# A decoder layer in which q and k are transposed as fp32 and split on the way out of PSUM, and two norms and a copy move from VectorE to ScalarE

## The chip, the cores and the metric

The kernel runs on one core of one Trainium2 chip. The metric is the time of one execution in microseconds (us) of device time; the times given are medians over runs. Engines are called by their names in the profile: PE (TensorE matmuls), PEld (its weight loads), DVE (VectorE), ACT (ScalarE), POOL (GpSimd) and SP (SyncE, which only issues DMAs here).

## What is computed

A decoder layer on x of 16 batch items x 256 tokens x 256 channels, in three parts, each added to x:

```
x = x + attn(layernorm(x))        # 16 heads of 16; q, k = rope(elu(.) + 1); softmax(q k^T / 4) v; plus a 3-tap conv of v
x = x + xattn(ctx, layernorm(x))  # q from layernorm(x), k and v from ctx (256 x 512 per item); masked softmax
x = x + ffn(layernorm(x))         # one shared SwiGLU expert + 64 routed ones, the best 8 of 64 gates per token
# routing, in the reference:
gates = softmax(x3 @ wg.T); w, idx = top_k(gates, 8); w = w / max(sum(w), eps)
```

Dividing the gates by the softmax's sum changes neither which eight are largest nor the ratio of one to the sum of the eight.

## The kernel before

The program has three blocks, with a barrier between them: attention and routing; the shared expert; the 64 routed experts.

**The attention block.** Its work is 32 items: items 0 to 15 are the self-attention of the 16 batch items, items 16 to 31 their cross-attention. Each item has 16 heads, so the block is a row of 512 heads. One loop index `n` runs over heads on every engine, and each engine goes through the same `n` with its own instructions, in order. Every kind of work is placed by a lag: `at(n, lag, first, last)` gives the item i for which n = 16 i + lag. A lag of -20 is "20 heads before head 0 of the item". The lags are a table written by hand (`HI_AT`, `REST_AT`, `TURN_AT`, `R_NORM` and so on); the engines wait for each other by semaphores.

For each head PE computes scores (`score`, L479), DVE finds the row maximum with a reduction over 128x512 (`find_max`, L787), and 17 heads later PE computes the scores again with the maximum folded in (`score_again`, L516), ACT exponentiates them (`again`, L657) and PE multiplies by the values (`sum_values`, L528). `score` of head n waits for `find_max` of head n-2, and `score_again` for the exponential two heads earlier, since each has two PSUM banks.

For scores of nearly fp32 accuracy q and k are taken as the sum of three bf16 parts (high, middle, low). Before the change, an item's q and k are split first: ACT writes the high part (`split_hi`, L673), POOL the remainder (L1034), DVE casts the middle part (L939), POOL writes the low part (L1038). Then PE transposes the three bf16 parts, 8 transposes of 128x128 each (`turn_part`, L507), into PSUM bank `XB`, and ACT copies each to `stg` (`stage`, L663), from where DMAs take it through DRAM into the layout that the scores want.

Self-attention items also need, ahead of their heads, a norm, the projections to q, k, v (PE, L549 and L551), elu and rope (DVE, POOL) and the convolution's taps (DVE L944, L948). Cross-attention items need a norm (`norm`, DVE L796, `xn<-X`), and the copy of the context's value half into `va` (`value`, DVE L817). After an item's cross-attention comes its routing on DVE (`route`): a norm into `row` (L796, `row<-X`), the softmax's division (L845, L847), the top eight (`max`, `match_replace`), weights (L857 to L865), slot numbers (L868 to L878), and five small instructions that write slot and token numbers as integers (L882 to L887). POOL then writes each token's number to DRAM with 8 indirect DMAs per 128 tokens (`scatter`, L350). The second 128 tokens of every item are scattered in the next block.

**The other blocks.** The shared expert runs on PE over 8 chunks of 512 tokens; POOL does the late scatters meanwhile. Each routed expert gathers its tokens by indirect DMA, multiplies, and adds its result to the output in DRAM.

## Time and profile before

| | |
|---|---|
| median of 3 runs | 1817.84 us (1816.52 to 1818.05) |
| the profiled execution, its time | 1822.22 us |
| its span, first to last instruction | 1820.5 us |
| busy share of the span | PE 88%, DVE 53%, ACT 40%, POOL 53% |
| mean granted TensorE clock | 0.946 |

The span is what the views of the trace add up to; 1.7 us of the execution's time lies outside it. The busy shares are means over three blocks with different limits, so they are to be read stage by stage.

### The profile page before, as it was taken

The numbers are of one execution on the slowest core, as the hardware profiler recorded it, in microseconds if no ns is written. First come the engines' busy times: TensorE is split into PE (matmuls) and PEld (weight loads), VectorE is DVE, ScalarE is ACT, GpSimd is POOL, SyncE is SP. The second block draws the span as 40 slices with busy tenths as digits, with TensorE's granted clock in tenths as the row PEclk, the third lists the DMA queues.
The fourth block names the chain that finished last, engine by engine and source line by source line (L and its number), as shares of the span: only waits on it lengthen the run. The fifth ranks groups of instructions, "written<-read, shape, count | busy, mean of one in ns | idle before, by whom it ended". The sixth has DMA issues, their size and how long they took to land. (4 is left out here: it accounts for less than half of the span.)

```text
span 1820.5 us, 34982 instructions
## 1 busy us (share of the span) xinstructions
PE 1601.0 (88%) x12306; PEld 1269.6 (70%) x12306; DVE 957.4 (53%) x2176; ACT 723.9 (40%) x1355; POOL 961.0 (53%) x1206
## 2 busy tenths in 40 slices
PE   4799999988877777776699987999999999999997
PEld 2355555554444444443588877999999999999997
DVE  5799999887888898886543331111121111112111
ACT  2477777766655555554233321111111111111111
POOL 5676666653355565555777742444444434444443
PEclk9899999999988888888799998999999999999999
DMA  6333333336545444342221115777777777777774
GB/s 180 97 111 100 106 106 107 106 118 187 150 126 123 124 145 125 111 116 64 78 47 47 28 32 177 244 242 244 250 264 258 243 238 244 248 251 260 252 243 131
DMA packets 107992, 287.75 MB, mean 158 GB/s; under 512 B 28356, under 2 KB 84868, under 8 KB 93412
## 3 DMA queue, kind: packets, MB, share of 16 engines
q1 hardware_dynamic: 81252, 262.51, 43.1%
q0 software_dynamic: 26624, 23.76, 7.9%
q8 instruction: 64, 1.05, 0.3%
q14 instruction: 52, 0.43, 0.1%
HBM read 234.90 MB, written 49.82 MB: 156 GB/s over the span
## 5 line engine op out<-in xcount | busy, mean ns | idle before, releaser
L657 ACT ACTIVATE ex<-bank 128x512 f32<-128x512 f32 x512 | 301.3, 597 | 234.7 <-PE bank L516 231.1
L1451 DVE TENSOR_TENSOR gTe<-bank,sge 128x480 f32<-128x480 f32 x128 | 84.1, 657 | 585.2 <-ACT sge L1427 585.2
L1339 POOL DMA_INDIRECT out<-yse,idx x128 | 184.9, 1445 | 377.4 <-DVE yse L1442 316.0
L787 DVE TENSOR_REDUCE nm<-bank 128x2 f32<-128x512 f32 x512 | 343.9, 683 | 65.9 <-PE bank L479 64.3
L479 PE MATMUL bank<-kT,qT 99*128 99x256 bf16 x1024 | 209.8, 288 | 111.9 <-DVE nm L787 103.0
L479 PEld LDWEIGHTS bank<-kT,qT 99*128 99x128 bf16 x1024 | 76.9, 100 | 267.6 <-DVE nm L787 151.7
L1382 PE MATMUL bank<-xgT,ew 128*128 128x160 f32 x1536 | 224.9, 304 | 15.5 <-DMA ew<-in_ew 14.7
L1427 ACT ACTIVATE sge<-bank 128x480 f32<-128x480 f32 x128 | 73.1, 571 | 404.3 <-PE bank L1382 404.3
L1382 PEld LDWEIGHTS bank<-xgT,ew 128*128 128x128 f32 x1536 | 214.3, 193 | 20.7 <-issue 18.9
L1382 PE MATMUL bank<-xgT,arena 128*128 128x160 f32 x1536 | 220.3, 300 | 2.4 <-DMA arena<-in_ew 1.9
L1382 PEld LDWEIGHTS bank<-xgT,arena 128*128 128x128 f32 x1536 | 211.0, 190 | 4.6 <-issue 3.9
L516 PE MATMUL bank<-qT,kT 102*128 102x256 bf16 x1024 | 207.3, 286 | 1.8 <-ACT ex L657 1.8
L528 PE MATMUL bank<-ex,va 128*32 128x256 f32 x2048 | 176.8, 417 | 0.8 <-ACT ex L657 0.8
L350 POOL DMA_INDIRECT slot_tok<-late_row,late_now x128 | 132.5, 1035 | 50.1 <-issue 35.8
L350 POOL DMA_INDIRECT slot_tok<-stok,sidx x128 | 130.5, 1019 | 45.1 <-issue 34.2
L1325 POOL DMA_INDIRECT xg<-rows,idx x128 | 119.6, 934 | 55.7 <-issue 38.7
L1157 PE MATMUL bank<-xs,w1s 128*128 128x512 f32 x576 | 134.7, 395 | 13.0 <-DVE w1s L1228 13.0
L1157 PEld LDWEIGHTS bank<-xs,w1s 128*128 128x128 f32 x576 | 109.4, 191 | 35.8 <-issue 13.1
L516 PEld LDWEIGHTS bank<-qT,kT 102*128 102x128 bf16 x1024 | 103.5, 103 | 22.8 <-ACT ex L657 3.7
L987 POOL TENSOR_TENSOR nmr<-nm 128x16 f32<-128x16 f32 x64 | 19.3, 302 | 184.2 <-DVE nm L787 184.2
L1396 PE MATMUL bank<-gTe,ew 128*128 128x160 f32 x768 | 110.9, 301 | 0.0
L1396 PE MATMUL bank<-gTe,arena 128*128 128x160 f32 x768 | 110.9, 301 | 0.0
(168 smaller groups left out, 2466.4 us busy)
## 6 DMA issues: line engine op xcount, KB each, us to landing
ew<-in_ew SPq DMA_DIRECT2D x32, 2304.0 KB, 8.9
arena<-in_ew SPq DMA_DIRECT2D x32, 2304.0 KB, 8.8
stk<-stg SPq DMA_DIRECT2D x96, 256.0 KB
qT<-stk SPq DMA_DIRECT2D x96, 256.0 KB
kT<-stk SPq DMA_DIRECT2D x96, 256.0 KB
cx<-in_ctx SPq DMA_DIRECT2D x16, 512.0 KB, 3.9
rows<-row SPq DMA_DIRECT2D x16, 320.0 KB, 2.6
xt_dram<-xnT SPq DMA_DIRECT2D x16, 256.0 KB, 2.9
```

Source lines behind the costliest of these rows:

```text
L350: pl.indirect_dma_start(out=slot_tok, out_offset=bass.IndirectOffsetOnAxis(ap=index, axis=0), in_=token, in_offset=None, bounds_check=SLOT ...
L479: ins = pe.matmul(bank[h % 2][:, tt * N:(tt + 1) * N], qT[i % 3][0:TOP, h, tt * P:(tt + 1) * P], kT[i % 3][0:TOP, h, :], start=True, stop= ...
L516: ins = pe.matmul(bank[2 + h % 2][:, tt * N:(tt + 1) * N], kT[i % 3][0:W, h, tt * P:(tt + 1) * P], qT[i % 3][0:W, h, :], start=True, stop= ...
L528: ins = pe.matmul(ZB[32 * j:32 * j + VW, q % 2 * N:(q % 2 + 1) * N], va[i % VA][:, tt, h, :], ex[:, h % (2 * G), tt * N:(tt + 1) * N], sta ...
L657: a.activation(ex[:, h % (2 * G), :], bank[2 + h % 2][:], ACT.Exp, scale=float(D) ** -0.5)\
L787: v.tensor_reduce(nm[:, :, h], bank[h % 2][:].rearrange("p (t n) -> p t n", t=T), AX, ALU.max, negate=True).then_inc(max_found, 1)
L1157: ins = pe.matmul(bank[2 * (j % 2) + half][:], w1s[a_][:, k, f:f + P], xs[par][b_][:, k, :], start=(k == 0 and n == 0), stop=(k == K2 - 1 ...
L1325: pl.indirect_dma_start(out=xg[k][:, c, :], out_offset=None, in_=rows, in_offset=bass.IndirectOffsetOnAxis(ap=idx[k][:, c:c + 1].bitcast(U ...
L1339: pl.indirect_dma_start(out=y, out_offset=bass.IndirectOffsetOnAxis(ap=idx[k][:, c:c + 1].bitcast(U32), axis=0), in_=yse[par][:, c, :], in ...
L1382: ins = pe.matmul(bank[2 * half + side][:, j * CAP:(j + 1) * CAP], wa[:, k, f:f + P], xgT[par][:, k, :], start=(k == 0), stop=(k == K2 - 1))
L1396: ins = pe.matmul(bank[5 + c][:, 0:CAP], wb[:, j, c * P:(c + 1) * P], gTe[par][:, j * CAP:(j + 1) * CAP], start=(j == 0), stop=(j == FT - 1))
L1451: v.tensor_tensor(gTe[par][:, half * HALF:(half + 1) * HALF], bank[2 * half][:, 0:HALF], sge[half][:], ALU.mult).then_inc(e_gated, 1)
```

## The change

1. **q and k.** PE transposes the unsplit fp32 values, in two halves of four 128x128 transposes (`turn_raw`), into bank XB. ACT copies the high part from there straight into `stg`, DVE subtracts it from the bank to get the remainder, ACT casts the middle part from the remainder, POOL subtracts it for the low part. The tile `parts` and `stage` are gone.
2. **Cross-attention.** The copy of the values and the norm of x are made by ACT. ACT applies a norm as scale and bias, so DVE also writes the negated mean (`minus`) and POOL the product of it and the scale (`shift`).
3. **Routing.** The norm into `row` is made by ACT. The gates stay undivided by the softmax's sum, and the lower bound on the sum of eight goes. One instruction writes all slot numbers of an item into a table, and the token numbers come from a table made once.
4. The convolution's transposed result goes through bank `YB`, and lags move.

```diff
-SCATTER = ADDED + 27
+SCATTER = ADDED + 28
...
-        RN = Steps(sem("route_norm"), "stats0 stats1 aggr0 aggr1 veps xn0 xn1")
-        RD = Steps(sem("route_dve"), "top_logit esum_inv gates top0 top1 "
-                                     "left0 left1 chosen wsum wmax winv wpart weights before0 before1 fits slot "
-                                     "val topv0 topv1 index late_index token late_token next")
+        RN = Steps(sem("route_norm"), "stats0 stats1 aggr0 aggr1 minus veps")
+        RD = Steps(sem("route_dve"), "top_logit top0 top1 "
+                                     "left0 left1 chosen wsum winv wpart weights before0 before1 fits slot "
+                                     "val topv0 topv1 index")
...
+        def raw_block(i, u, j):
 
             if i < B:
-                return r[u]
-            return xn[:] if u else cx[i % 2][:, :, 0:C]
+                return r[u][:, j * P:(j + 1) * P]
+            src = xn[:] if u else cx[i % 2][:, :, 0:C]
+            return src[:, j % T, j // T * P:(j // T + 1) * P]
 
         def part_of(i, u, p):
+
             if i < B:
-                return parts[:, p, u, :, :].rearrange("p s c -> p (s c)")
-            return parts[:, p, :, 1 - u, :]
-
-        def rem_of(i, u):
-            return rem[u][:] if i < B else rem[u][:].rearrange("p (t c) -> p t c", t=T)
+                return stg[:, p, :, :].rearrange("p s (c t n) -> p (s c) t n", c=2, t=T)[:, :, u, :]
+            return stg[:, p, 1 - u, :].rearrange("p (j n) -> p j n", n=P)
+
+        def rem_of(u):
+            return rem[u][:].rearrange("p (j n) -> p j n", n=P)
...
-        HI_AT, REST_AT, MID_AT, LO_AT = (-23, -20), (-20, -19), (-19, -18), (-18, -17)
+        RAW_AT, HI_AT, REST_AT, MID_AT, LO_AT = (-22, -18), (-21, -17), (-20, -16), (-18, -15), (-17, -14)
...
-        TURN_AT = (-18, -16, -14)
-        WRITE_AT, READ_AT = (-16, -14, -12), (-10, -9)
+        WRITE_AT, READ_AT = (-16, -14, -13), (-11, -10)
...
-        LEP_MID, LEP_TAPS, LEP_TURN = -18, (-16, -14, -12, -11), -6
+        LEP_MID, LEP_TAPS, LEP_TURN = -16, (-15, -14, -12, -11), -1
...
-            ADDED + d for d in (1, 2, 3, 5, 10, 11, 13, 14, 15, 17, 18, 22, 23, 25))
+            ADDED + d for d in (1, 2, 3, 5, 11, 12, 14, 15, 16, 18, 19, 23, 24, 26))
...
-                def turn_part(i, p):
-                    eng.wait_ge((hi_made, mid_made, lo_made)[p], 2 * i + 2)
-                    reach(eng, staged, 3 * i + p)
-                    if p == 0:
-                        reach(eng, lep_added, min(i, B))
+                def turn_raw(i, u):
+                    if i < B:
+                        eng.wait_ge(roped, 2 * i + u + 1)
+                    elif u == 0:
+                        eng.wait_ge(in_ctx[i % 2], ctx_count(i - B))
+                    else:
+                        eng.wait_ge(ctx_normed, 2 * (i - B) + 2)
+                    reach(eng, rest_made, 2 * i + u)
+                    if u == 0:
                         reach(eng, sum_used, 2 * (i - 4) + 2)
-                    for side in range(2):
-                        for ct in range(2):
-                            for tt in range(T):
-                                at_ = side * 2 * N + ct * N + tt * P
-                                ins = pe.transpose(xb16[:, at_:at_ + P], parts[:, p, tt, side, ct * P:(ct + 1) * P],
-                                                   identb[:])
+                    for j in range(4):
+                        ins = pe.transpose(XB[:, j * P:(j + 1) * P], raw_block(i, u, j), ident[:])
...
-                def stage(i, p):
-                    eng.wait_ge(turned, 3 * i + p + 1)
-                    reach(eng, stk_st[(i - 1) % 2], 48 * ((i - 1) // 2 + 1))
-                    a.activation(stg[:, :, p, :], xb16.rearrange("p (s n) -> p s n", s=2), ACT.Copy).then_inc(staged, 1)
-
                 def split_hi(i, u):
-                    if i < B:
-                        eng.wait_ge(roped, 2 * i + u + 1)
-                    elif u == 0:
-                        eng.wait_ge(in_ctx[i % 2], ctx_count(i - B))
-                    else:
-                        eng.wait_ge(normed, 2 * i + 2)
-                    reach(eng, turned, 3 * (i - 1) + 1)
-                    a.activation(part_of(i, u, 0), unsplit(i, u), ACT.Copy).then_inc(hi_made, 1)
+                    eng.wait_ge(turned, 2 * i + u + 1)
+                    if u == 0:
+                        reach(eng, stk_st[(i - 1) % 2], 48 * ((i - 1) // 2 + 1))
+                    a.activation(part_of(i, u, 0), XB[:].rearrange("p (j n) -> p j n", n=P), ACT.Copy).then_inc(hi_made, 1)
+
+                def split_mid(i, u):
+                    eng.wait_ge(rest_made, 2 * i + u + 1)
+                    a.activation(part_of(i, u, 1), rem_of(u), ACT.Copy).then_inc(mid_made, 1)
...
+                    if (i := at(n, VALUES - 2, B, ITEMS)) is not None:
+                        eng.wait_ge(in_ctx[i % 2], ctx_count(i - B))
+                        reach(eng, summed, QUARTETS * (i - VA + 1))
+                        a.activation(va[i % VA][:, :, :, 0:D], cx[i % 2][:, :, C:2 * C].rearrange("p t (h d) -> p t h d", d=D),
+                                     ACT.Copy).then_inc(ctx_valued, 1)
+                    if (i := at(n, NORM[1], B, ITEMS)) is not None:
+                        eng.wait_ge(rooted, i + 1)
+                        xn_free(eng, i)
+                        for tt in range(T):
+                            a.activation(placed(xn[:, tt, :]), slots(rows_of(xrow(i - B), tt)), ACT.Identity,
+                                         scale=rstd[:, tt:tt + 1], bias=shift[:, tt:tt + 1]).then_inc(ctx_normed, 1)
+                    if (i := at(n, R_NORM, B, ITEMS)) is not None:
+                        b = i - B
+                        reach(eng, rows_st[b % 2], 16 * (b // 2))
+                        eng.wait_ge(route_rooted, b + 1)
+                        for tt in range(T):
+                            a.activation(row[b % 2][:, tt, 0:C], rows_of(xrow(b), tt), ACT.Identity,
+                                         scale=rstd3[:, tt:tt + 1], bias=shift3[:, tt:tt + 1]).then_inc(row_normed, 1)
...
-                        step(v.reciprocal(ersum[:], esum[:]))
-                        RD.wait(eng, "esum_inv", b)
-                        step(v.tensor_tensor(gates[:], eg[:], ersum[:].unsqueeze(2).to_broadcast([P, T, E]), ALU.mult))
-                        RD.wait(eng, "gates", b)
                         for tt in range(T):
-                            step(v.max(top[:, tt, :], gates[:, tt, :]))
+                            step(v.max(top[:, tt, :], eg[:, tt, :]))
...
-                        step(v.tensor_scalar(sidx[b % 2][:], topv[:, 0, :], -1.0, FAR, ALU.mult, ALU.add))
-                        step(v.tensor_scalar(late_idx[:, b * TOPK:(b + 1) * TOPK], topv[:, 1, :], -1.0, FAR, ALU.mult, ALU.add))
-                        step(v.tensor_copy(stok[b % 2][:], tok_f[:, 0:1]))
-                        step(v.tensor_copy(late_tok[:, b:b + 1], tok_f[:, 1:2]))
-                        RD.wait(eng, "late_token", b)
-                        step(v.tensor_scalar(tok_f[:], tok_f[:], float(N), None, ALU.add))
+                        step(v.tensor_scalar(slot_idx[:, b * T * TOPK:(b + 1) * T * TOPK].rearrange("p (t j) -> p t j", t=T),
+                                             topv[:], -1.0, FAR, ALU.mult, ALU.add))
...
-                    for i, u in split_at(n, MID_AT):
-                        eng.wait_ge(rest_made, 2 * i + u + 1)
-                        reach(eng, turned, 3 * (i - 1) + 2)
-                        v.tensor_copy(part_of(i, u, 1), rem_of(i, u)).then_inc(mid_made, 1)
+                    for i, u in split_at(n, REST_AT):
+                        eng.wait_ge(hi_made, 2 * i + u + 1)
+                        reach(eng, lo_made, 2 * (i - 1) + u + 1)
+                        v.tensor_tensor(rem_of(u), XB[:].rearrange("p (j n) -> p j n", n=P), part_of(i, u, 0), ALU.subtract)\
+                            .then_inc(rest_made, 1)
...
+                            pl.tensor_tensor(shift[:], minus[:], rstd[:], ALU.mult).then_inc(rooted, 1)
...
-                    for i, u in split_at(n, REST_AT):
-                        eng.wait_ge(hi_made, 2 * i + u + 1)
-                        reach(eng, mid_made, 2 * (i - 1) + u + 1)
-                        reach(eng, lo_made, 2 * (i - 1) + u + 1)
-                        pl.tensor_tensor(rem_of(i, u), unsplit(i, u), part_of(i, u, 0), ALU.subtract).then_inc(rest_made, 1)
                     for i, u in split_at(n, LO_AT):
                         eng.wait_ge(mid_made, 2 * i + u + 1)
-                        reach(eng, turned, 3 * (i - 1) + 3)
-                        pl.tensor_tensor(part_of(i, u, 2), rem_of(i, u), part_of(i, u, 1), ALU.subtract).then_inc(lo_made, 1)
+                        pl.tensor_tensor(part_of(i, u, 2), rem_of(u), part_of(i, u, 1), ALU.subtract).then_inc(lo_made, 1)
...
```

In the order of instructions the change stands as follows. The first place is PE in the self-attention stage, in the heads around an item's transposes of values (`vTs`); before, two of the three groups of eight bf16 transposes of `parts` lie there:

```order
L283 MATMUL bank<-ident,vTs 128x128 x4
L479 MATMUL bank<-kT,qT 128x256 x2
L516 MATMUL bank<-qT,kT 128x256 x2
L544 MATMUL bank<-ident,oT 128x128 x4
L479 MATMUL bank<-kT,qT 128x256 x2
L516 MATMUL bank<-qT,kT 128x256 x2
L507 MATMUL bank<-identb,parts 128x128 x8
L528 MATMUL bank<-ex,va 32x256 x4
L479 MATMUL bank<-kT,qT 128x256 x2
L516 MATMUL bank<-qT,kT 128x256 x2
L528 MATMUL bank<-ex,va 32x256 x4
```

After the change, at the same place (`arena` is the tile that holds the roped q and k; line numbers are those of the changed kernel):

```order
L278 MATMUL bank<-ident,vTs 128x128 x4
L474 MATMUL bank<-kT,qT 128x256 x2
L511 MATMUL bank<-qT,kT 128x256 x2
L542 MATMUL bank<-ident,oT 128x128 x4
L474 MATMUL bank<-kT,qT 128x256 x2
L511 MATMUL bank<-qT,kT 128x256 x2
L503 MATMUL bank<-ident,arena 128x128 x4
L526 MATMUL bank<-ex,va 32x256 x4
L474 MATMUL bank<-kT,qT 128x256 x2
L511 MATMUL bank<-qT,kT 128x256 x2
L278 MATMUL bank<-ident,lep 128x128 x4
```

Eight transposes of a bf16 part became four of fp32 values (two such groups in an item instead of three), and the convolution's result (`lep`) moved here.

The second place is DVE in a cross-attention item with routing, from the weights of one item's routing onward. Before:

```order
L865 TENSOR_TENSOR row<-eg,wr 128x2x64
L787 TENSOR_REDUCE nm<-bank 128x2
L817 COPY va<-cx 128x32x16
L787 TENSOR_REDUCE nm<-bank 128x2
L939 CAST parts<-rem 128x2x256
L787 TENSOR_REDUCE nm<-bank 128x2
L906 RECIPROCAL rden<-bank 128x16
L909 TENSOR_TENSOR otmp<-bank,rden 128x256
L939 CAST parts<-rem 128x2x256
L796 TENSOR_SCALAR row<-X,mv,rstd 128x256 x2
L787 TENSOR_REDUCE nm<-bank 128x2
L915 TENSOR_TENSOR X<-X,otmp 128x2x128
```

After:

```order
L857 TENSOR_TENSOR row<-gates,wr 128x2x64
L798 TENSOR_REDUCE nm<-bank 128x2 x2
L893 RECIPROCAL rden<-bank 128x16
L896 TENSOR_TENSOR otmp<-bank,rden 128x256
L798 TENSOR_REDUCE nm<-bank 128x2
L902 TENSOR_TENSOR X<-X,otmp 128x2x128
L798 TENSOR_REDUCE nm<-bank 128x2
L928 TENSOR_TENSOR rem<-bank,stg 128x512
```

The copy into `va`, the two casts and the norm into `row` are gone from between the maxima (L787, now L798); a subtraction from the bank is new.

The third place is ACT in the same kind of item, where that work lands. After the change, from one copy of sums (`oT`) to the next:

```order
L676 ACTIVATE oT<-bank 128x512
L656 ACTIVATE ex<-bank 128x512 x2
L667 ACTIVATE stg<-rem 128x512
L715 ACTIVATE row<-X,shift,rstd 128x256 x2
L656 ACTIVATE ex<-bank 128x512
L663 ACTIVATE stg<-bank 128x512
L656 ACTIVATE ex<-bank 128x512
L708 ACTIVATE xn<-X,shift,rstd 128x256 x2
L656 ACTIVATE ex<-bank 128x512
L667 ACTIVATE stg<-rem 128x512
L656 ACTIVATE ex<-bank 128x512 x3
L676 ACTIVATE oT<-bank 128x512
```

Both norms and both middle casts stand within four heads of each other, each ahead of an exponential.

## Rows read from the trace of the kernel before

**Rows 1.** The page: span, and TensorE's granted clock in 40 slices.
```profile
span 1820.5 us, 34982 instructions
...
PEclk9899999999988888888799998999999999999999
```

**Rows 2.** Busy time by stretch: length, each engine's busy us, clock, DMA.
```profile
105.80:361.80 256.00, 248.89 (x2157) 150.83 (x2156) 236.07 (x447) 193.86 (x331) 170.74 (x276) 1.00 0.36 104
361.80:489.50 127.70, 109.14 (x1018) 61.21 (x1017) 109.46 (x223) 87.14 (x145) 54.62 (x99) 0.94 0.51 153
489.50:790.60 301.10, 229.09 (x1994) 130.65 (x1992) 256.61 (x737) 168.48 (x309) 170.34 (x245) 0.85 0.45 127
790.60:875.70 85.10, 55.52 (x493) 30.91 (x493) 57.01 (x227) 38.55 (x82) 47.44 (x62) 0.83 0.25 74
```

**Rows 3.** The same stretches, DVE's head maxima (L787) alone: count in brackets.
```profile
105.80:361.80 256.00, 119.47 (x176) 1.00 0.36 104
361.80:489.50 127.70, 64.27 (x96) 0.94 0.51 153
489.50:790.60 301.10, 117.31 (x176) 0.85 0.45 127
```

**Rows 4.** Timeline of PE within one self-attention item: start, us, work.
```profile
239.06 0.60 PE L283 MATMUL bank<-ident,vTs 128*128 128x128 f32 x4
239.50 0.38 PE L479 MATMUL bank<-kT,qT 99*128 99x256 bf16 x2
...
243.76 0.38 PE L479 MATMUL bank<-kT,qT 99*128 99x256 bf16 x2 [0.65 <-DVE nm L787]
...
244.19 0.61 PE L507 MATMUL bank<-identb,parts 128*128 128x128 bf16 x8
244.64 1.08 PE L549 MATMUL bank<-arena,xnT 128*128 128x512 f32 x2
```

**Rows 5.** DVE in 105.8 to 361.8: xcount, busy, mean ns, idle before.
```profile
L939 DVE CAST parts<-rem 128x512 bf16<-128x512 f32 x22 | 19.6, 892 | 3.9 <-POOL rem L1034 3.9
...
L918 DVE TENSOR_TENSOR X<-X,bank 128x512 f32<-128x512 f32 x11 | 7.6, 687 | 0.8
```

**Rows 6.** DVE in 489.5 to 790.6, the same columns.
```profile
L787 DVE TENSOR_REDUCE nm<-bank 128x2 f32<-128x512 f32 x176 | 117.3, 682 | 22.5 <-PE bank L479 22.4
L796 DVE TENSOR_SCALAR row<-X,mv,rstd 128x256 f32<-128x256 f32 x22 | 24.6, 1162 | 0.0
L817 DVE COPY va<-cx 128x512 f32<-128x512 f32 x11 | 20.1, 1824 | 0.0
...
L796 DVE TENSOR_SCALAR xn<-X,mv,rstd 128x256 f32<-128x256 f32 x21 | 9.6, 493 | 0.0
...
L939 DVE CAST parts<-rem 128x512 bf16<-128x512 f32 x22 | 9.1, 413 | 0.0
...
L887 DVE TENSOR_SCALAR tok_f<-tok_f 128x2 f32<-128x2 f32 x10 | 3.3, 326 | 0.3
...
L841 DVE TENSOR_REDUCE nml<-bank 128x2 f32<-128x128 f32 x11 | 3.2, 292 | 17.1 <-PE bank L634 17.1
...
L860 DVE TENSOR_SCALAR wsum<-wsum 128x2 f32<-128x2 f32 x11 | 1.8, 168 | 0.4
```

**Rows 7.** PE in 489.5 to 790.6, the same columns.
```profile
L479 PE MATMUL bank<-kT,qT 99*128 99x256 bf16 x353 | 76.1, 301 | 71.8 <-DVE nm L787 67.2 <-issue 2.6 <-DMA kT<-biasT 0.3
```

**Rows 8.** ACT in 489.5 to 790.6, the same columns.
```profile
L657 ACT ACTIVATE ex<-bank 128x512 f32<-128x512 f32 x176 | 102.8, 598 | 125.3 <-PE bank L516 124.2
L663 ACT ACTIVATE stg<-bank 128x1024 bf16<-128x1024 bf16 x34 | 34.7, 1022 | 6.3 <-PE bank L507 6.2
```

**Rows 9.** ACT in 105.8 to 361.8: its only scale-and-bias instruction.
```profile
L720 ACT ACTIVATE lep<-vTs,bl_sb,wl_sb 128x256 f32<-128x256 f32 x22 | 12.0, 604 | 0.0
```

**Rows 10.** Timeline of POOL at the end of the attention block.
```profile
845.09 0.72 POOL L1041 TENSOR_TENSOR rstd<-veps,mhalf 128x2 f32<-128x2 f32 x1 [2.76 <-DVE veps L833]
...
873.09 0.97 POOL L350 DMA_INDIRECT slot_tok<-stok,sidx  x1 [0.30 <-issue]
```

180 lines of the change are left out of this document (85 added, 95 removed).

## The prediction

> **What bounds the kernel now.** I read the page first, for the slices of the clock, then the busy times by stretch, then in each stretch the groups of instructions and the timeline. On the page the TensorE clock is full for the early slices and between 0.8 and 0.9 from the middle of attention on [rows 1]. Only the attention block is touched, so the stretches after 875.7 us stay as they are. The stretches [rows 2], with the count of head maxima in each [rows 3], give the pace by item (16 heads):
>
> - *Self-attention, 105.8 to 361.8:* 176 maxima are 11 items, 256.0 / 11 = 23.3 us each. PE is busy 248.9 of 256.0 us at full clock and is the bound. It idles 0.65 us once in an item, waiting for a head maximum [rows 4]. DVE is at 92%.
> - *Between, 361.8 to 489.5:* 96 maxima, 127.7 / 6 = 21.3 us an item. Neither engine is full: DVE 86%, PE 85% at a mean clock of 0.94.
> - *Cross-attention with routing, 489.5 to 790.6:* 301.1 / 11 = 27.4 us an item. DVE is busy 256.6 / 11 = 23.3 us of it and idles 4.0, of which (22.5 + 17.1) / 11 = 3.6 us is for PE [rows 6]. PE waits 67.2 / 11 = 6.1 us an item for maxima [rows 7] and runs at a mean clock of 0.85. So DVE bounds it: PE waits for DVE, its clock falls from 2.4 to 1.2 GHz in part of each item, after such waits, and then DVE waits for PE at some places. ACT is at 56%, POOL at 57%.
> - *The end, 790.6 to 875.7:* from 845.1 us on POOL issues scatters nearly without a gap to 873.1 + 1.0 [rows 10]; they end the block, not DVE.
>
> **The change, stretch by stretch.**
>
> *PE, self-attention.* Eight bf16 transposes take the sequencer 244.64 - 244.19 = 0.45 us, four fp32 ones 239.50 - 239.06 = 0.44 us [rows 4]. Three groups of the first go (1.35 us), two of the second come (0.88): 0.5 us less. The cost of an fp32 transpose thus has a row, and it is twice a bf16 one, not more. By the Trainium skill (FP8 and Floating Point Precision, TensorE Precision Notes) true fp32 takes four passes through the array. By that rule eight fp32 transposes would take 8 x 4 x 0.056 = 1.8 us, 0.45 more than now, and the stretch would come out 5 us longer instead of shorter; the row of the transposes of `vTs` contradicts it here.
>
> *DVE, self-attention.* The two casts to the middle part cost 0.89 us each on the mean in this stretch and only 0.41 in the later one [rows 5, 6]: here some are held up. They are replaced by two subtractions that read PSUM; the nearest row, an addition from a bank on 128x512, is 0.69 us [rows 5]. That is 0.4 us less an item, and the 3.9 / 11 = 0.35 us wait for POOL's remainder goes, for POOL no longer makes it. The wait of 0.65 us on PE stands where DVE is late in its item; with DVE earlier by 0.75 us most of it should go. Bounds per item: 0.5 (PE's work alone) to 1.15 (all of the wait too), less than nothing only if a new wait comes. I take 1.1, as the cast before that wait is just what changes: 11 items, **12 us** (range 5 to 13).
>
> *DVE, cross-attention with routing.* Gone per item [rows 6]: the norm into `row` 24.6 / 11 = 2.24; the copy into `va` 20.1 / 11 = 1.83; the norm of x 0.91 (21 instructions, 9.6 us); two casts 0.83; the token counter's update 0.33, the gates' division at no more than that, and five small ones (reciprocal, bound, slot and token numbers) at 0.17 each: 7.3 us in all. Added: two subtractions at 0.69 and two negated means at 0.17: 1.7. Net 5.6; I take 5.2, because small instructions start before the one ahead has ended, so their durations overstate them. DVE's work falls from 23.3 to 18.1 us. With the idle time it has now, 4.0, an item takes 22.1.
>
> *ACT, cross-attention.* Three copies to `stg` go, 3 x 1.02 = 3.07 us [rows 8]. The high part costs the same as before; two middle casts and the value copy come at about 0.6 each, the duration of a 128x512 exponential [rows 8], and four norm instructions on 128x256, whose nearest row is the scale-and-bias of the convolution at 0.60 [rows 9]: 1.8 + 2.4 = 4.2 us. ACT's load goes from 168.5 / 11 = 15.3 to 16.5 us of some 22: it isn't the bound on the mean. But the four norms and both middle casts stand in four heads, ahead of exponentials: about 4 x 0.6 + 4 x 0.6 + 3 x 0.6 = 6.6 us of ACT for four heads, against some 5.5 at the new pace. PE's `score_again` waits there for exponentials, then `score` behind it, then DVE. I take 0.8 us an item for it. The new period is 22.9 us, the gain 4.5 an item, **50 us** in 11 items. Bounds: DVE idles no more than now and ACT costs nothing, 5.3 us an item (58); PE's half-clock stretches, now hidden under the norm and copy on DVE, come to light and DVE idles 2 us more, 2.5 (28). By the Trainium skill (ScalarE: Activation LUTs, Rules for kernel authors) additions and multiplications belong on VectorE, which is up to three times as fast. The rows say 1.16 us for a norm on DVE beside this POOL load against 0.60 for the like on ACT; by the rule the norms should stay, and 3.1 of the 7.3 us removed would be no gain.
>
> *Between.* Value copy and norm of x go, the split costs 0.5 more, a negated mean 0.17: about 2.0 us less DVE at the prices above. PE is as busy as DVE there, so I count two thirds: 1.3 x 6 = **8 us** (3 to 12).
>
> *The end.* Two routings before 845.1 us lose 2.24 of norm and about 1.1 of small work each: **5 us** (2 to 7). Behind that mark the same scatters follow one another, only placed a head later, and the POOL queue hides what DVE saves. If POOL were not there, up to 2 us more would show.
>
> *The start.* The first item's chain from rope to the DMAs loses three groups of transposes and three copies of 1.02 in a row, and gains nothing like it; some of that is hidden behind projections of the next item on PE. **3 us** (0 to 6).
>
> *POOL and SP.* POOL loses two subtractions an item and gains two small products. The DMAs are as many, and are issued on the same queue at lags -16, -14, -13 instead of -16, -14, -12, the reads a head earlier; ten heads remain until the scores need them.
>
> Sum: 12 + 50 + 8 + 5 + 3 = 78 us. The profiled execution took 1822.2 us, so 1744 for its like; it stands 4.4 us above the median of the runs, 1817.8, so the median after should be **1740 us**.
>
> **The rivals.**
>
> 1. *PE's clock recovers.* If PE idles less behind DVE, its stretches at 1.2 GHz vanish in the routed stretch (mean clock from 0.85 towards 1.00), DVE's waits for PE fall from 3.6 to perhaps 2 us, and an item takes 18.1 + 2.4 + 0.8 = 21.3: 18 us more gained, **1722 us**. For it: PE's waits are 6.1 us an item and much of the reason goes. Against: DVE stays the longest of the engines at 18.1 us an item, and the routing's steps still come in one burst, behind which PE waits.
> 2. *ACT takes over the place of DVE.* In the routed stretch the middle casts also wait for DVE's remainder, with exponentials queued behind them, and each norm pair for POOL's product behind scatters of 1.0 us. If these cost 3 us an item instead of 0.8, 24 us of the gain goes: **1764 us**; with the same in the stretch between, 1775. For it: ACT is in order, and PE has just two banks of exponentials. Against: ACT idles 125.3 / 11 = 11.4 us an item for PE today.
> 3. *Slower.* The split is now one chain through bank XB: PE, ACT, DVE, then PE again for the second half. Each of ACT's two middle casts and two high copies, and PE's second transpose, waits in order for an engine that may be late, with all heads queued behind. To eat 78 us over 32 items x 4 hand-overs they need 0.6 us each; above that the kernel is slower: at 1.0 us, 128 - 78 = 50 us over, **1868 us**. For it: the hand-overs from high part to remainder are one head apart. Against: `score` ties PE to within two heads of DVE, and each hand-over has one or two heads, 1.4 us or more.
> 4. *Nothing changes:* DVE's work goes but PE at half clock fills the time. 1818 us.
>
> **How the numbers follow.** The forecast, with gains inside its bounds (1718 to 1768 for the median), has 0.60; the clock's recovery 0.14; ACT as bound 0.16; slower 0.06; no change 0.04. The forecast's terms at their ends give 38 to 96 us less, and they seldom all lie at one end. The range 1712 to 1776 takes in the first rival's time and the second's, and leaves out about 0.2: the last two cases, and larger deviations of the first three on both sides. A measurement of this kernel tells 0.2% (3.6 us) from no change. Faster by more 0.91, within it 0.03, slower by more 0.06.
>
> **What would show each step.** In the profile after: a self-attention item at 22.2 us and PE still busy over 95% there; 16 transposes fewer in it, 0.44 to 0.5 us per group of four; the new subtraction at 0.69; a routed item at about 22.9 us with DVE busy 18 and ACT 16.5; norms on ACT at 0.6 each; the half clock still there, but in fewer slices; the scatters' tail the same 29 us from its first to its last. Wrong it would be if ACT's exponentials wait for DVE's remainder in the list of waits, if the score matmuls wait for ACT, or if DVE idles more than 5 us an item for PE.

## The result, and the profile after

The changed kernel takes **1701.2 us** (median of 4 runs, 1698.85 to 1701.65) against 1817.2 us for the kernel before on the same chip: ratio **0.936 [0.934, 0.938]**. Forecast were 1740 us and a range of 1712 to 1776; the kernel is faster than that range allows. The gain is 116 us where 78 were forecast. In the experiments below, one run of e10 (7662 us) and one of e17 (2031 us) lie far above their other three and are left out of their medians. The page of the profiled execution: in before eight slices in a row have the granted clock at 8 tenths and the next one at 7 [rows 1]; here most slices of cross-attention are at 9:

```profile
span 1699.5 us, 33490 instructions
...
PEclk9899999999998999988999979999999999999999
```

The busy times by stretch, in the columns of [rows 2]. A stretch ends at the head maximum that begins the same item as in [rows 2 and 3]; the last two are the shared expert and the 64 experts:

```profile
92.80:332.80 240.00, 240.00 (x1981) 144.48 (x1980) 229.51 (x447) 177.62 (x320) 150.12 (x253) 1.00 0.38 111
332.80:447.90 115.10, 102.00 (x920) 56.89 (x919) 96.25 (x212) 85.93 (x156) 38.84 (x90) 0.96 0.57 168
447.90:691.00 243.10, 200.02 (x1812) 114.93 (x1811) 206.85 (x626) 174.29 (x330) 140.83 (x241) 0.94 0.59 156
691.00:771.40 80.40, 52.60 (x496) 30.39 (x493) 52.33 (x191) 40.57 (x81) 49.61 (x69) 0.85 0.28 84
771.40:987.10 215.70, 203.87 (x1152) 179.96 (x1152) 92.23 (x144) 67.16 (x105) 149.23 (x168) 0.97 0.17 46
987.10:1699.50 712.40, 682.50 (x5120) 676.32 (x5120) 134.19 (x256) 126.11 (x320) 304.27 (x256) 0.98 0.74 242
```

Set against the stretches of before (us), with the term that the forecast gave each. The span before is that of its profiled execution, which stands 4.4 us above the median of its runs, so the gain is 121 us here and 116 by the medians:

| stretch | before | after | gain | forecast |
|---|---|---|---|---|
| start, to item 2 | 105.8 | 92.8 | 13.0 | 3 |
| self-attention, 11 items | 256.1 | 240.0 | 16.1 | 12 |
| between, 6 items | 127.7 | 115.1 | 12.6 | 8 |
| routed, 11 items | 301.1 | 243.0 | 58.1 | 50 |
| end of attention | 85.2 | 80.4 | 4.8 | 5 |
| shared expert | 216.7 | 215.7 | 1.0 | 0 |
| 64 experts | 728.0 | 712.4 | 15.6 | 0 |
| span | 1820.5 | 1699.5 | 121.0 | 78 |

In self-attention PE is now busy without a gap, 21.8 us an item. In the routed stretch VectorE is busy 206.9 / 11 = 18.8 us an item (18.1 forecast) and idles 3.3. Its groups there, in the columns of [rows 6]. Both norms and the value copy are gone, and the wait of the routing maximum for PE (`nml`) has fallen from 17.1 to 5.6 us:

```profile
L798 DVE TENSOR_REDUCE nm<-bank 128x2 f32<-128x512 f32 x177 | 118.2, 684 | 26.8 <-PE bank L474 25.9 <-issue 0.2
...
L928 DVE TENSOR_TENSOR rem<-bank,stg 128x512 f32<-128x512 f32 x23 | 15.6, 679 | 0.0
...
L839 DVE TENSOR_REDUCE nml<-bank 128x2 f32<-128x128 f32 x11 | 3.2, 292 | 5.6 <-PE bank L633 5.6
```

PE in the same stretch [rows 7]: it waits 27.8 us for maxima instead of 67.2, and 11.2 us for DMAs, where it waited 0.3 before.

```profile
L474 PE MATMUL bank<-kT,qT 99*128 99x256 bf16 x352 | 71.9, 287 | 35.6 <-DVE nm L798 27.8 <-DMA kT<-biasT 6.1
L511 PE MATMUL bank<-qT,kT 102*128 102x256 bf16 x353 | 71.8, 286 | 7.5 <-DMA qT<-nmT 5.1 <-ACT ex L656 2.4
```

ScalarE there [rows 8]. Each of its new instructions is at the 0.6 us expected, but the norm of x at 0.82:

```profile
L656 ACT ACTIVATE ex<-bank 128x512 f32<-128x512 f32 x176 | 103.0, 599 | 65.9 <-PE bank L511 63.5 <-issue 0.5
L708 ACT ACTIVATE xn<-X,shift,rstd 128x256 f32<-128x256 f32 x22 | 16.9, 819 | 0.0
...
L715 ACT ACTIVATE row<-X,shift,rstd 128x256 f32<-128x256 f32 x22 | 11.9, 590 | 0.0
L702 ACT ACTIVATE va<-cx 128x512 f32<-128x512 f32 x11 | 7.1, 646 | 0.0
```

### The profile page after: what moved, and what is told of

Its sections match the earlier page's. It is cut to its first block and busy times, and to the rows that moved or that the text cites. A ratio compares the mean times of both kernels' runs of the same rounds, so it can differ in the third digit from the quotient of the medians.

```text
span 1699.5 us, 33490 instructions
## 1 busy us (share of the span) xinstructions
PE 1541.8 (91%) x11794; PEld 1237.1 (73%) x11794; DVE 878.2 (52%) x2015; ACT 707.8 (42%) x1371; POOL 886.8 (52%) x1175
## 5 line engine op out<-in xcount | busy, mean ns | idle before, releaser
L798 DVE TENSOR_REDUCE nm<-bank 128x2 f32<-128x512 f32 x512 | 343.3, 683 | 63.1 <-PE bank L474 61.4
L1332 POOL DMA_INDIRECT out<-yse,idx x128 | 184.8, 1444 | 361.8 <-DVE yse L1435 323.7
L474 PE MATMUL bank<-kT,qT 99*128 99x256 bf16 x1024 | 205.0, 283 | 54.6 <-DVE nm L798 39.8
L511 PE MATMUL bank<-qT,kT 102*128 102x256 bf16 x1024 | 202.2, 279 | 11.9 <-DMA qT<-nmT 7.4
L526 PE MATMUL bank<-ex,va 128*32 128x256 f32 x2048 | 170.9, 402 | 0.6 <-ACT ex L656 0.6
L346 POOL DMA_INDIRECT slot_tok<-tokens,slot_idx x128 | 128.1, 1001 | 55.1 <-issue 41.8
L1026 POOL TENSOR_TENSOR stg<-rem,stg 128x512 bf16<-128x512 f32 x64 | 75.7, 1183 | 96.5 <-ACT stg L667 96.2
L511 PEld LDWEIGHTS bank<-qT,kT 102*128 102x128 bf16 x1024 | 100.1, 100 | 35.0 <-ACT ex L656 9.7
```

The costliest lines, as they stand in the source:

```text
L346: pl.indirect_dma_start(out=slot_tok, out_offset=bass.IndirectOffsetOnAxis(ap=index, axis=0), in_=token, in_offset=None, bounds_check=SLOT ...
L474: ins = pe.matmul(bank[h % 2][:, tt * N:(tt + 1) * N], qT[i % 3][0:TOP, h, tt * P:(tt + 1) * P], kT[i % 3][0:TOP, h, :], start=True, stop= ...
L511: ins = pe.matmul(bank[2 + h % 2][:, tt * N:(tt + 1) * N], kT[i % 3][0:W, h, tt * P:(tt + 1) * P], qT[i % 3][0:W, h, :], start=True, stop= ...
L526: ins = pe.matmul(ZB[32 * j:32 * j + VW, q % 2 * N:(q % 2 + 1) * N], va[i % VA][:, tt, h, :], ex[:, h % (2 * G), tt * N:(tt + 1) * N], sta ...
L798: v.tensor_reduce(nm[:, :, h], bank[h % 2][:].rearrange("p (t n) -> p t n", t=T), AX, ALU.max, negate=True).then_inc(max_found, 1)
L1332: pl.indirect_dma_start(out=y, out_offset=bass.IndirectOffsetOnAxis(ap=idx[k][:, c:c + 1].bitcast(U32), axis=0), in_=yse[par][:, c, :], in ...
```

## The experiments

Part 1 is the split (transposes in fp32, three parts from PSUM, with its new places in the order), part 2 the value copy and norms on ScalarE, part 3 the tables and unnormalised gates. DVE in the table is VectorE. All times are medians; "ratio" is to the runs of the kernel before on the same chip, with its 95% interval. The experiments ran on five chips, on which the medians of before lie between 1816.0 and 1820.6 us, so small differences are read from the ratios. The columns of stretches come from the one profiled execution of each, cut as in the table above.

| kernel | us | ratio | self item | routed item | experts |
|---|---|---|---|---|---|
| before | 1817.2 | 1 | 23.28 | 27.4 | 728.0 |
| e1 before, buffers moved | 1819.3 | 1.000 [0.998, 1.002] | 23.28 | 27.7 | 726.9 |
| e8 before, tables | 1815.9 | 0.999 [0.997, 1.001] | 23.28 | 27.4 | 727.3 |
| e9 before, remainder on DVE | 1830.4 | 1.006 [1.004, 1.009] | 23.26 | 28.2 | 731.0 |
| e5 before, norm and copy moved | 1805.6 | 0.993 [0.991, 0.996] | 23.28 | 25.8 | 726.2 |
| e13 before, routing later | 1788.6 | 0.984 [0.981, 0.987] | 23.28 | 25.0 | 729.5 |
| e14 before, e5 and e13 | 1789.0 | 0.985 [0.982, 0.988] | 23.28 | 24.8 | 727.8 |
| e3 part 1 alone | 1730.9 | 0.950 [0.947, 0.954] | 21.82 | 24.3 | 712.7 |
| e10 e3, spare subtractions | 1742.6 | 0.958 [0.953, 0.962] | 21.89 | 25.4 | 714.0 |
| e6 e3, norm a place later | 1726.6 | 0.953 [0.947, 0.959] | 21.82 | 23.8 | 713.5 |
| e4 part 2 undone | 1726.8 | 0.949 [0.945, 0.952] | 21.82 | 24.0 | 714.2 |
| e17 after, routing earlier | 1719.9 | 0.945 [0.942, 0.949] | 21.82 | 23.7 | 715.3 |
| after | 1701.2 | 0.936 [0.934, 0.938] | 21.82 | 22.1 | 712.4 |
| e2 after, buffers moved | 1697.8 | 0.933 [0.929, 0.937] | 21.82 | 22.0 | 712.0 |
| e18 after, reads later | 1695.2 | 0.933 [0.928, 0.938] | 21.82 | 21.5 | 712.4 |
| e16 after, tensor more | 1699.4 | 0.935 [0.932, 0.938] | 21.82 | 21.8 | 712.2 |
| e12 after, 256 matmuls more | 1701.3 | 0.936 [0.932, 0.940] | 21.82 | 21.6 | 717.8 |
| e7 after, 512 matmuls more | 1715.8 | 0.944 [0.940, 0.947] | 21.82 | 22.0 | 724.5 |
| e11 the same behind the experts | 1708.3 | 0.940 [0.934, 0.945] | 21.82 | 21.5 | 725.7 |
| e15 after, 512 DVE copies more | 1718.8 | 0.945 [0.942, 0.949] | 21.82 | 21.6 | 715.4 |

Kernels whose routed stretch is the same code (after, e2, e7, e11, e12, e15, e16) give 21.5 to 22.1 us an item, so a difference of under 0.6 in that column is not one. The stretch between scatters too: 121.6 to 127.7 us in before, e1 and e8, 110.0 to 115.1 in the seven.

**Is it where the buffers lie? (e1, e2)** One unused tile ahead of the others, 448 bytes in before and 64 in after:

```diff
+        pad = sb("pad", [P, 112])      # e1, in before
+        pad = sb("pad", [P, 16])       # e2, in after
```

> The kernel before with one unused tile of 448 bytes a partition put ahead of arena, so that arena and the first expert buffer start at multiples of 512 bytes as they do after the change (59392 and 81920) and not 64 bytes past one (58944 and 81472). Everything else is as before. Theory A, addresses: the 15.5 us that the expert block lost (728.0 to 712.5) come from where the expert weights land; the block then takes about 712 here, the attention block stays at 875.7, and the median is near 1802. Theory B, the expert block's gain comes from something else that the change brought (shorter program, another phase of its DMAs): the block stays at 728, the median at 1817.

> The changed kernel with an unused tile of 64 bytes a partition ahead of arena, so that both buffers start 64 bytes past a multiple of 512, as before the change. Theory A, addresses: the expert block goes back to about 728 us, weight loads from 8.1 to 8.5 us, median near 1717. Theory B: the block stays at 712 and the median at 1701.

Each stays with its own kernel in the experts and in self-attention, and within 4 us in every other stretch; theory B holds in both. Addresses in SBUF, as far as these two shifts move them, explain neither the experts nor the routed item.

**What does each part give? (e3, e4)** In e4 the value copy and the four norms stand on VectorE again; in e3 the gates' division, the bound, and the separate slot and token copies too (its scatters still read the tables).

```diff
-                            a.activation(row[b % 2][:, tt, 0:C], rows_of(xrow(b), tt), ACT.Identity,
-                                         scale=rstd3[:, tt:tt + 1], bias=shift3[:, tt:tt + 1]).then_inc(row_normed, 1)
+                        ln_norm([rows_of(xr, tt) for tt in range(T)], mv3, rstd3, [rw[:, tt, 0:C] for tt in range(T)],
+                                row_normed)
...
+                        step(v.reciprocal(ersum[:], esum[:]))
+                        step(v.tensor_tensor(even[:], eg[:], ersum[:].unsqueeze(2).to_broadcast([P, T, E]), ALU.mult))
```

> The changed kernel with the norms and the value copy back on VectorE (at their lags) and the routing's removed VectorE instructions put back (division of the gates, lower bound, five small writes); what stays of the change is part 1, the split of q and k, and the new lags. The theory of my prediction: self-attention keeps 21.8 us an item and the fill its 92.8 us; a routed item goes to about 26.8 (only two casts for two subtractions there, minus a little PE work and the stage copies): 301 - 243 = 58 us of the routed stretch nearly all come back, in all about 1701 + 50 + 8 + 4 = 1763. Rival: the split itself gives the routed stretch much of its gain, by fewer transposes and no third hand-over, and the item goes to 25 or less: 1743 or less.

> The changed kernel with only part 2 undone: norm of x, norm into row and value copy of cross-attention back on VectorE. By the prices of the prediction this puts 2.24 + 0.91 + 1.83 - 0.2 us of VectorE an item back: a routed item 22.1 + 4.3 to 4.8 = 26.6 at most, the stretch between up to 2 us an item more: 1701 + 45 + 10 + 4 = 1760. Rival, the clock: if the gain came from PE no longer falling to 1.2 GHz, the mean granted clock of the routed stretch falls from 0.94 back to 0.85 with it. If ScalarE's load in part 2 had cost something (0.8 us an item in my sum), the time put back is less, about 3.8 an item and 1748.

Both runs miss what was expected of them (1763 and 1760): e3 falls in its rival's range. Part 1 alone gives 90 us (1820.6 on that chip to 1730.9); part 3 gives four more, which the intervals don't tell from none, and part 2 the remaining 26 to 29 (1726.8 to 1701.2, or to the 1697.8 of e2 on the same chip). In the routed item part 1 gives 3.1 us (27.4 to 24.3) and parts 2 and 3 only 2.2. The forecast had it the other way: the removed work of parts 2 and 3 carried nearly all of the 4.5. The next runs ask what in part 1 shortens a stretch in which it adds work to the bounding engine.

**Is VectorE held up by GpSimd? (e5, e6, e9, e10)** The mean of 1162 ns for the norm into `row` [rows 6] hides two kinds. VectorE around one pair in before, and GpSimd in the same time:

```profile
568.13 0.42 DVE L939 CAST parts<-rem 128x512 bf16<-128x512 f32 x1
568.47 2.31 DVE L796 TENSOR_SCALAR row<-X,mv,rstd 128x256 f32<-128x256 f32 x2
570.69 0.68 DVE L787 TENSOR_REDUCE nm<-bank 128x2 f32<-128x512 f32 x1
```
```profile
568.38 1.03 POOL L350 DMA_INDIRECT slot_tok<-stok,sidx  x1 [0.15 <-issue]
569.44 1.17 POOL L1038 TENSOR_TENSOR parts<-rem,parts 128x512 bf16<-128x512 f32 x1
```

The first norm of the pair takes 0.41 us. The second begins at 568.8, under a scatter of GpSimd. Undisturbed it would end at 569.2; it lasts 1.98 us and ends at 570.78, 0.17 us behind GpSimd's subtraction of the lowest part. By the records that subtraction begins only at 569.44, so what holds the norm from 569.2 until then isn't shown; the profile's times on GpSimd are rough. A scatter alone does not do it in e3, where the pair takes 0.85 us in all:

```profile
588.60 0.85 DVE L796 TENSOR_SCALAR row<-X,mv,rstd 128x256 f32<-128x256 f32 x2
588.34 0.99 POOL L352 DMA_INDIRECT slot_tok<-tokens,slot_idx  x1 [0.17 <-issue]
```

Where such a norm begins 0.16 us into a subtraction and no scatter stands ahead (486.0 us in before), it lasts 1.25 us and ends 0.15 us behind it. A *hold* is here what an instruction of VectorE takes beyond the shortest of its kind, where that is over 0.15 us. Holds are 33.8 us in the routed stretch of before, 16.7 in the norm into `row` and 15.6 in the value copy; in e3 they are 6.7 and in after 3.0. e5 moves just these two in before:

```diff
-            ADDED + d for d in (1, 2, 3, 5, 10, 11, 13, 14, 15, 17, 18, 22, 23, 25))
+            ADDED + d for d in (1, 2, 3, 8, 10, 11, 13, 14, 15, 17, 18, 22, 23, 25))
-                    if (i := at(n, VALUES, 0, ITEMS)) is not None:
+                    if (i := at(n, VALUES, 0, B)) is not None or (i := at(n, VALUES - 2, B, ITEMS)) is not None:
```

> The kernel before, with the routed row norm 3 places later and cross-attention's value copy 2 places earlier in the order, nothing else. Theory collision (a VectorE instruction that works in SBUF alone and meets GpSimd's subtraction is held until that ends: in the trace of before 1.99 us for the second row norm and 1.89 for the value copy, where undisturbed ones take 0.41): both fall to 0.4 to 0.5 us, 2.9 us an item leave VectorE, the routed item falls from 27.4 to 24.5-25.2 us and the kernel by 25 to 32 us, to 1787-1795; the other stretches stay. Rival (the gain of part 1 in the routed stretch comes from its own work, fewer transposes and no staging): 0 to 8 us.

VectorE's groups in the routed stretch of e5, in the columns of [rows 6]:

```profile
L915 DVE TENSOR_TENSOR X<-X,otmp 128x256 f32<-128x256 f32 x22 | 24.0, 1090 | 0.0
L939 DVE CAST parts<-rem 128x512 bf16<-128x512 f32 x22 | 18.1, 822 | 0.0
...
L796 DVE TENSOR_SCALAR row<-X,mv,rstd 128x256 f32<-128x256 f32 x22 | 8.0, 405 | 0.0
L817 DVE COPY va<-cx 128x512 f32<-128x512 f32 x11 | 4.8, 434 | 0.0
```

The two are at 0.41 and 0.43 us, as expected, but GpSimd's subtractions now hold the attention's addition into `X` (1.09 us instead of 0.41) and the casts (0.82 instead of 0.41). Holds are still 24.7 us, 9.1 less than in before, and the kernel gained 12 us and not 25 to 32. VectorE's idle time fell too, from 44.5 to 34.5 us in the stretch, so not all of the 12 us are holds. Moving an instruction out of the way hands the hold to the next.

e9 takes the first subtraction of the split off GpSimd instead, and e10 puts two such on it in part 1 alone:

```diff
-                        pl.tensor_tensor(rem_of(i, u), unsplit(i, u), part_of(i, u, 0), ALU.subtract).then_inc(rest_made, 1)
+                        v.tensor_tensor(rem_of(i, u), unsplit(i, u), part_of(i, u, 0), ALU.subtract).then_inc(rest_made, 1)
```
```diff
+                    for i, u in split_at(n, (-20, -19)):
+                        reach(eng, spare_made, 2 * i + u - 1)
+                        pl.tensor_tensor(spare[u][:], idle[:], idle[:], ALU.subtract).then_inc(spare_made, 1)
```

> The kernel before, with the split's first subtraction on VectorE in place of GpSimd, at the same places of the order: 2 GpSimd subtractions of 1.17 us an item fewer, two SBUF subtractions on VectorE of 0.5 to 0.7 more. TensorE's transposes and ScalarE's staging copies stay. Theory collision (part 1's gain in the routed stretch is GpSimd leaving VectorE alone): the value copy falls from 1.82 to 0.42 us, VectorE is held less elsewhere too, the routed item falls by 1 to 2 us to 25.4-26.4, the kernel by 10 to 22 us. Rival (transposes and staging gave it): VectorE has 1.1 us an item more to do, the routed item grows to 28-28.5, the kernel is 5 to 12 us slower.

> Part 1 alone (parts 2 and 3 undone in the kernel after), with two 128x512 subtractions an item more on GpSimd, at the places that the first subtraction of the split has in before; their result is not used. Theory collision: the value copy on VectorE is held again, 0.42 us to 1.5-1.9, the routed item grows from 24.3 to 25.3-26.5, the kernel from 1731 to 1742-1755. Rival: GpSimd is at 57% and takes them in its idle time, 1729 to 1735.

In e9 the value copy comes nearly free (0.60 us, undisturbed 0.42), and the norm stays held, since the other subtraction is still there:

```profile
L796 DVE TENSOR_SCALAR row<-X,mv,rstd 128x256 f32<-128x256 f32 x22 | 24.7, 1164 | 0.0
...
L940 DVE TENSOR_TENSOR rem<-xn,parts 128x512 f32<-128x512 f32 x11 | 7.4, 677 | 0.0
...
L817 DVE COPY va<-cx 128x512 f32<-128x512 f32 x11 | 6.6, 597 | 0.0
L841 DVE TENSOR_REDUCE nml<-bank 128x2 f32<-128x128 f32 x11 | 3.2, 292 | 17.1 <-PE bank L634 17.1
```

VectorE got 13.5 us of holds less and 14.8 us of subtractions more, and the kernel is 10 us slower, as the rival had it: taking this subtraction off GpSimd is not the source of part 1's gain. In e10 the holds grow from 6.7 to 19.4 us, the item by 1.05 us and the kernel by 12 us: here a hold costs about what it lasts. It didn't fall where I put it down: the value copy is at 0.75 us, the larger part went to `wsum` (0.87 us instead of 0.17) and `val`:

```profile
L855 DVE TENSOR_SCALAR wsum<-wsum 128x2 f32<-128x2 f32 x11 | 9.6, 871 | 0.4
```

e6, which was to bring a hold back:

```diff
-            ADDED + d for d in (1, 2, 3, 5, 11, 12, 14, 15, 16, 18, 19, 23, 24, 26))
+            ADDED + d for d in (1, 2, 3, 6, 11, 12, 14, 15, 16, 18, 19, 23, 24, 26))
```

> Part 1 alone (parts 2 and 3 undone in the kernel after), with the routed row norm one place later, where GpSimd's last subtraction of the split now stands. Theory collision: the second or first row norm of an item goes from 0.45 us to 1.5-2.0, the routed item from 24.3 to 25.3-25.9 and the kernel from 1731 to 1742-1748. Rival: 1729 to 1733.

It went the other way, 4 us faster (within its interval, nothing): the holds stayed at 6.8 us. The head number alone doesn't say who meets whom; with queues that run apart by up to a head, only a trace does.

**The places of the routing (e13, e14, e17).** In part 1 the routing steps from the turn on, and the scatters, stand one head later. e13 does this in before and nothing else; e17 undoes it in after:

```diff
-SCATTER = ADDED + 27
+SCATTER = ADDED + 28
-            ADDED + d for d in (1, 2, 3, 5, 10, 11, 13, 14, 15, 17, 18, 22, 23, 25))
+            ADDED + d for d in (1, 2, 3, 5, 11, 12, 14, 15, 16, 18, 19, 23, 24, 26))
```

> The kernel before with the routing's places from its turn on, and the scatters, one head later, as in after; nothing else. Theory places: VectorE's wait for the routing logits falls from 17.1 us in 11 items to 5 to 7, the routed item from 27.4 to 26.2-26.8, the kernel by 6 to 13 us. Rival (the waits follow from TensorE's work and clock, and only move): 0 to 3 us, and the time is idle at another instruction.

> The kernel before with e13's places and with the row norm and the value copy moved as in e5: no work removed or added. If the two add up: routed item 24.7 to 25.2 us (e5 gave 1.6 of the 27.4), kernel 1785 to 1796. If they take from one another, 1797 to 1805.

> The kernel after with the routing from its turn on, and the scatters, one head earlier, at the places of before; nothing else. Theory places (TensorE then has the turn of the sums, the sums of values and the logits in one head, and VectorE waits behind): the wait for the routing logits grows from 0.5 to 1.5 us an item, the routed item from 22.1 (21.5 to 22.1 in the runs with the same code there) to 23.0-24.3, the kernel from 1700 to 1710-1724. Rival (VectorE's slack in after covers it): 1697 to 1704.

This is the main piece. **No work removed, two lines of constants raised by one: 29 us** in before, over twice what I expected, and 19 us in after, as expected. PE in before, where the routing logits (L634) come:

```profile
580.11 0.38 PE L516 MATMUL bank<-qT,kT 102*128 102x256 bf16 x2
580.33 0.60 PE L544 MATMUL bank<-ident,oT 128*128 128x128 f32 x4
580.86 0.64 PE L528 MATMUL bank<-ex,va 128*32 128x256 f32 x8
581.43 1.10 PE L634 MATMUL bank<-wg_sb,xnT 128*128 128x64 f32 x8
582.37 0.38 PE L479 MATMUL bank<-kT,qT 99*128 99x256 bf16 x2
```

The turn of the sums, a quartet's values and the logits stand in one head. From 580.33 to 582.37 PE makes no scores, VectorE runs out of maxima and idles 1.56 us. In e13 scores come between them, and VectorE idles 0.51. PE there, and then the routing maximum of VectorE in before and in e13:

```profile
565.91 0.60 PE L544 MATMUL bank<-ident,oT 128*128 128x128 f32 x4
566.44 0.64 PE L528 MATMUL bank<-ex,va 128*32 128x256 f32 x8
567.01 0.39 PE L479 MATMUL bank<-kT,qT 99*128 99x256 bf16 x2
567.24 0.38 PE L516 MATMUL bank<-qT,kT 102*128 102x256 bf16 x2
567.56 0.64 PE L528 MATMUL bank<-ex,va 128*32 128x256 f32 x8
568.12 1.11 PE L634 MATMUL bank<-wg_sb,xnT 128*128 128x64 f32 x8
```
```profile
582.57 0.29 DVE L841 TENSOR_REDUCE nml<-bank 128x2 f32<-128x128 f32 x1 [1.56 <-PE bank L634]
569.27 0.29 DVE L841 TENSOR_REDUCE nml<-bank 128x2 f32<-128x128 f32 x1 [0.51 <-PE bank L634]
```

The whole routed stretch, e13 and then e17, in the columns of [rows 2]:

```profile
485.20:759.80 274.60, 219.97 (x1979) 128.36 (x1977) 252.17 (x731) 165.10 (x307) 168.61 (x243) 0.84 0.51 139
```
```profile
444.10:704.90 260.80, 212.36 (x1820) 121.36 (x1817) 210.95 (x633) 177.58 (x333) 143.53 (x243) 0.89 0.53 147
```

VectorE's idle time goes from 44.5 us in before [rows 2] to 274.6 - 252.2 = 22.4 in e13, at a clock of 0.84 (0.85 in before): the wait for the logits falls from 17.1 to 5.6, that for scores from 22.4 to 10.3. That is 22.1 of the 26.5 us by which the stretch is shorter; the other 4.4 are less busy time, for the holds changed as well (33.8 to 27.8). e17 brings back both the 17.1 and the stacked order, and 49.9 us of idle time against 36.3 in after. Moved with the logits are the routing's other steps and the scatters; the rows point to the logits, but they weren't moved alone, so that it is they is argued and not shown. e14 falls in the interval that I gave for gains that add up, but only since e13 gave more than expected: beside e13 it is the same time, and e5's move adds nothing (holds are 27.8 us in e13 and 23.7 in e14).

**The experts (e7, e8, e11, e12, e15, e16).** Their code and data are the same, and yet each of before's kin takes 726 to 731 us and each of after's 712 to 715. What PE waits for there, the weights, in before and after (us in total, times, longest):

```profile
PE bank L1382 <- DMA ew<-in_ew: 14.7, 19, 2.8
PE bank L1382 <- DMA arena<-in_ew: 1.9, 3, 1.4
```
```profile
PE bank L1375 <- DMA ew<-in_ew: 5.4, 9, 1.7
PE bank L1375 <- DMA arena<-in_ew: 1.1, 1, 1.1
```

A load of 2304 KB takes 8.53 us from issue to its last packet in before (mean of 63) and 8.12 in after. The median packet is the same, 686 ns; the slowest hundredth is at 2.04 us and at 1.79. The runs:

```diff
+                for _ in range(512):            # e7, e11; 256 in e12
+                    pe.matmul(bank[0][0:16, 0:16], identb[:, 0:16], identb[:, 0:16])
+                for j in range(512):            # e15
+                    v.tensor_copy(spare[:, j:j + 1], identb[:, 0:1])
+    room = nc.dram_tensor("room", (P, 256), F32, kind="Internal").ap()      # e16
```

> The kernel after with 512 matmuls of 16x16 behind TensorE's last routing work, in the wait for the last scatters, so that TensorE's program is as long as in before when it comes to the expert block. Theory program length (the expert block depends on where its instructions stand): expert block 725 to 730 us instead of 712. Rivals (tables, or what else the change touches): 711 to 715. The stretch from the last item to the shared block grows by 0 to 10 us in any case.

> The kernel before with slot numbers and token numbers in one table each, as in after, and nothing else. Theory tables: expert block 711 to 715 us instead of 728. Rivals: 725 to 730. Everything else within 1 us of before.

> The kernel after with 256 matmuls of 16x16 behind TensorE's last routing work. If the length counts by steps or by alignment, the expert block is 712 or 724 us; if it counts in proportion, 718.

> The kernel after with the same 512 matmuls of 16x16, but behind TensorE's last work of the expert block. Theory place (what counts is how many instructions stand ahead of the expert block): the weight loads take 8.12 us on the mean as in after, the time is that of after plus 20 to 30 us for the matmuls themselves at the end. Rival (the length of the whole program counts, for where the tensors lie): 8.4 us, and 12 us more on top.

> The kernel after with 512 copies of one column behind VectorE's last routing work, in the wait for the last scatters, and a tile for them. If the length of any engine's program counts: weight loads of the expert block 8.3 us on the mean instead of 8.12, the block 717 to 724. If only TensorE's program counts: 8.12 and 711 to 715.

> The kernel after with one tensor of 128 KB more in the device's memory, written once by one DMA of 64 KB at the end of attention. If it is where the tensors lie: the weight loads change, 8.3 to 8.5 us on the mean. If it is the instructions: 8.12, expert block 711 to 715, kernel 1698 to 1704.

In e7, 512 matmuls ahead of the shared expert, PE waits for weights as in before:

```profile
PE bank L1379 <- DMA ew<-in_ew: 14.8, 17, 2.2
PE bank L1379 <- DMA arena<-in_ew: 1.3, 1, 1.3
```

In e15, 512 VectorE copies at the same point (that lengthen the end of attention by 25 us):

```profile
PE bank L1378 <- DMA ew<-in_ew: 8.2, 11, 1.9
PE bank L1378 <- DMA arena<-in_ew: 0.4, 1, 0.4
```

| | after | e16 | e15 | e12 (256) | e7 (512) | e11 (512 behind) | e8 | before |
|---|---|---|---|---|---|---|---|---|
| mean load, us | 8.12 | 8.13 | 8.17 | 8.31 | 8.39 | 8.37 | 8.48 | 8.53 |
| PE waits for weights, us | 6.5 | 5.5 | 8.6 | 10.5 | 16.1 | 13.1 | 16.6 | 16.6 |

The change took 12306 - 11794 = 512 matmuls out of PE's program, and putting as many back brings most of the 15.6 us back, and half as many about a third (717.8, as a cost in proportion would have it). The loads are as long with the matmuls ahead of the experts and behind them. In e11 part of the 725.7 is the matmuls themselves: PE's last work for an expert begins 9.4 us later in the block than in after, and 12.1 later in e7. The median of e12 doesn't show its 5.4 us: its routed stretch was among the shorter ones of that code. It isn't the tables (e8) nor where a tensor of the device's memory lies (e16), and VectorE's program counts little or nothing (e15, 8.17 us between the two values expected). So the weight loads grow with the number of instructions in TensorE's program, in this kernel some 0.25 us a load for 512 matmuls. That accounts for about 12 of the 15.6 us; the rest is open. By which path it works no run shows. The fetching of the program is the obvious thought: the two queues that carry instructions move 1.48 MB in the whole span of before and 1.37 in that of after. But in the expert block itself the larger of them moves 8 packets (0.13 MB) in before, after and e7 alike, and 12 in e11, and the mechanism stays open.

**A faster one? (e18)** The reads of the stacked parts one head later, so that SyncE issues the rows of maxima ahead of them:

```diff
-        WRITE_AT, READ_AT = (-16, -14, -13), (-11, -10)
+        WRITE_AT, READ_AT = (-16, -14, -13), (-10, -9)
```

> The kernel after with the reads of the stacked parts one head later, at before's places. SyncE issues seven reads in 4.7 us, ahead of the rows of transposed maxima for which TensorE waits 5.1 us in the routed stretch; behind them, these rows go out earlier. If that wait goes: 3 to 6 us faster, 1694 to 1698. If the reads then come too late for the scores: TensorE waits for them, 1702 to 1715.

The wait for `qT<-nmT` falls from 5.1 to 2.0 us and the median to 1695.2, but its runs spread from 1689.8 to 1705.5 and its ratio overlaps that of after. It is the fastest median measured, not shown to be faster.

## Why the prediction was wrong

**The step that failed first: "Only the attention block is touched, so the stretches after 875.7 us stay as they are."** They lost 16.6 us, 15.6 of them in the experts. By e7 and e11 most of that comes with the 512 instructions fewer in TensorE's program: putting as many back returns 12.1 us. Without the 16.6 the gain at the median would have been some 100 us and the time about 1718, inside the range. The whole miss, 121.2 us in the table against 78, is 16.6 here, 10.0 at the start, 8.1 in the routed stretch, 4.6 between, 4.1 in self-attention and 0.2 less at the end.

**The routed stretch: 50 forecast, 58.1 measured; the sum is near, its reasons aren't.** It took VectorE's work at the durations of [rows 6] and kept its idle time: "With the idle time it has now, 4.0, an item takes 22.1". VectorE's work came out at 18.8 us and not 18.1, the idle time at 3.3 and not 4.0, and they add up to the same 22.1 by luck; the whole difference to the 22.9 is the 0.8 for ScalarE. The reasons behind both halves were off. The durations 1.16 and 1.83 us were for 2.8 us an item no work but holds, which part 1 removes by itself (e3: 0.41 to 0.45 and 0.42). So parts 2 and 3 took 238.2 - 206.9 = 31.3 us of VectorE, 2.8 an item, not some 6, and gave 2.2 us. And the idle time was not a given: 2 us an item of it came from PE's three blocks of work in one head. The change moved them apart by a place in the order that I had read in the diff and priced at nothing. By the runs, the 58.1 us are 26.5 for the places (e13), 7.2 for the rest of part 1 (274.6 to 267.4) and 24.4 for parts 2 and 3 (267.4 to 243.0). One execution of each stands behind these, and the same code gives 236.2 to 243.0 us there, so the 7.2 are hardly clear of nothing. My 0.8 us an item for ScalarE wasn't due: PE waits 2.4 us for exponentials in the whole stretch. ScalarE's load is 15.8 us an item, forecast 16.5. The comparison of a norm at 1.16 us on VectorE with 0.60 on ScalarE was thus unfair to VectorE, which makes it in 0.41 when nobody holds it. The rule that I had set against this row, that additions and multiplications belong on VectorE (the Trainium skill, ScalarE: Activation LUTs, Rules for kernel authors), agrees with the undisturbed rows: 0.41 against 0.59, and 0.42 against 0.65 for the copy. Its factor of three is for bf16, and these are fp32. Moving them still paid here (e4 to after, 26 us), as VectorE is the fuller engine.

**The start: 3 us forecast, 13.0 measured, outside its bounds.** In before both first and both last subtractions ran behind one another on GpSimd, then transposes and staging copies of 1.0 us; the first read of the stacked parts is issued at 43.40 us, in after at 38.88. The first maximum comes at 49.7 us instead of 55.6. The other 7.1 us are the first two items, 24.9 and 25.2 us in before, 22.4 and 20.6 in after: they are items like the others, and I had counted no gain for them.

**Self-attention: 12 forecast, 16.1 measured, above its bound of 13.** The wait of 0.65 us went altogether, 7.1 us, as "most of it should". PE's own work fell by (248.9 - 240.0) / 11 = 0.81 us an item and not 0.5. A group of eight bf16 transposes lasts 0.51 us on the mean of 33 and not 0.45, the one value I had read; four fp32 ones 0.53 to 0.59, above the 0.44 I had taken. Three of the first less two of the second make 0.42 us; the rest is not accounted for. By the rule that I had weighed (the Trainium skill, FP8 and Floating Point Precision, TensorE Precision Notes) the four passes would have made it 5 us longer. This trace doesn't agree: the stretch is 16.1 us shorter, and an fp32 transpose takes 0.56 / 4 = 0.14 us against 0.51 / 8 = 0.064 for a bf16 one, 2.2 times as long.

**Between: 8 forecast, 12.6 measured,** above its bound of 12 by less than the spread of the same code. VectorE's work fell by (109.46 - 96.25) / 6 = 2.2 us an item (2.0 forecast), and nearly all of it came through, not two thirds. **The end** came as forecast: 4.8 us for 5, and the scatters' tail is 30.1 us long, 29.0 before.

**The rivals.** The clock did recover in part, from 0.85 to 0.94, and at 22.1 us the item lies between the forecast (22.9) and that rival (21.3), which rested on fewer waits behind VectorE. But in e13 the item loses 2.4 us at 0.84 (0.85 in before), and e2 and e7, the same code as after in that stretch, take 241.7 and 242.2 us at a clock of 0.90, where after takes 243.1 at 0.94. So the clock is not what carries the routed gain. ScalarE did not become the bound, and the hand-overs of the split cost nothing that shows: PE waits there for no engine but VectorE in self-attention before, and for none in after.

## What to carry to other kernels

Before work is moved off an engine, look at single instructions and not at the mean: here the means far above the fastest of their kind were holds beside work of another engine, and they went, or moved on, with changes of the order. Look for places where the engine that feeds the bound has several blocks of work within one head: here spreading them gave 29 us without removing any, about as much as all the work moved to ScalarE. And a stretch whose code is unchanged is not thereby fixed; for a loop that runs at the rate of its loads, keep some per cent of the range for it.

## What the runs showed of the hardware

- VectorE's instructions that work in SBUF alone (a norm or copy of 0.41 us) last 1.25 us when they begin 0.16 us into a two-input subtraction of GpSimd (1.17 us), and 1.9 to 2.0 us when they begin under a scatter that such a subtraction follows (before). The maxima and the subtraction that read PSUM take 0.68 us, and never over 0.70, in any run, though 49 to 97 of the 512 maxima meet such a subtraction.
- The same kernel with 512 more small matmuls, ahead of or behind the expert block, has weight loads of 8.37 to 8.39 us instead of 8.12, and an expert block that is longer by 12.1 us (9.4 at PE's last work for an expert when they stand behind it). 512 small VectorE instructions give 8.17.
- In self-attention four fp32 transposes of 128x128 of q or k take the sequencer 0.53 to 0.59 us (after), eight bf16 ones 0.45 to 0.55 (before): an fp32 one costs about twice a bf16 one.
